# Column attention on one core: x transposed behind v instead of behind the gate, the ring of PSUM banks numbered anew

## What was changed

The transposes and copies of x move from the third step's fills, behind the gate, to the fourth step's, behind v. The item numbers of x, v and the last turns follow the new order, and so do the numbers left out in the last pass. With them v and its group's first turn share a half, so one wait in `mix` is left out. In the last group the third turn moves to ring1, where the three fillers of `tail` wrote; those are gone.

```diff
-        FILLS = {"x": 0, "z0": 4, "z2": 6, "v": 11, "gate": 17}
-        AT_START = {("v", 0): 12, ("x", 1): 11}
-        SKIPPED = [18, 22, 24, 27, 29]
+        FILLS = {"x": 2, "z0": 4, "z2": 6, "v": 10, "gate": 17}
+        AT_START = {("x", 0): 0, ("v", 0): 12, ("x", 1): 11}
+        SKIPPED = [20, 22, 24, 28, 29]
...
-            more = [[("z0", 1)], [("z2", 1)], [("gate", 0), ("x", 2)], [("v", 1)]][k % TPG]
+            more = [[("z0", 1)], [("z2", 1)], [("gate", 0)], [("v", 1), ("x", 2)]][k % TPG]
...
         def turn_item(k):
-            return 9 * (k // TPG) + 14 + 2 * (k % TPG) + k % TPG // 2
+            return 9 * (k // TPG) + 14 + 2 * (k % TPG) + k % TPG // 3
...
                 if t == 0:
                     v_item = fill_item("v", it, kn // TPG)
-                    pe.wait_ge(emptied[place(v_item)], through(it, v_item))
+                    if place(v_item) != place(item):
+                        pe.wait_ge(emptied[place(v_item)], through(it, v_item))
...
                 turn(it, TPI - 1)
-                keep_busy(bank[2], 3)
                 work_read(it, TPI - 3)
```

## The computation

```python
x = _layernorm(x, ln_g, ln_b)               # of swapaxes(_gn(x)): R x S x C
gate = sigmoid(x @ wg + bg)
q, k, v = (x @ wq) * factor, x @ wk, x @ wv # split in 8 heads of 32
aff = einsum('brshc,brthc->brhst', q, k) + bias
w = softmax(aff, axis=-1)
out = einsum('brhst,brthc->brshc', w, v) * gate
out = out.reshape(..., 256) @ wo + bo
return x_in + swapaxes(out, -2, -3)
```

## Baseline

| what | value |
|---|---|
| median of 3 runs | 185.58 us (185.1 to 186.09) |
| profiled execution, its span | 185.08 us, 183.3 us |
| TensorE matmuls busy | 167.1 us (91%) |
| VectorE busy | 131.9 us (72%) |
| ScalarE busy | 98.1 us (54%) |
| GpSimd busy | 78.5 us (43%) |
| chain of waits that ended last | TensorE 65%, VectorE 13%, issue 10% |
| TensorE's waits for VectorE's sum of halves (out_sum) | 2.5 us in 9 times |
| granted clock 176.00 to 178.30, 178.30 to 179.50 us | 1.00, 0.69 |

### One profiled run, no edit

One profiled execution on the slowest core, in us unless ns is written; L12 is line 12 of the kernel. 1 busy time (PEld: TensorE's weight loads), 2 busy tenths in 40 slices (PEclk: granted clock), 3 DMA queues, 4 the chain that ended last, 5 costly groups with the idle time before them and its releaser, 6 DMA issues.

```text
span 183.3 us, 9946 instructions
## 1 busy us (share of the span) xinstructions
PE 167.1 (91%) x4096; PEld 113.5 (62%) x4096; DVE 131.9 (72%) x360; ACT 98.1 (54%) x178; POOL 78.5 (43%) x112
## 2 busy tenths in 40 slices
PE   7799999899999999999999999999999999998761
PEld 2467454575766847667648667577677585775541
DVE  0375966678686886886886869868968777787551
ACT  0303267765855676557658566666575576543400
POOL 8514335727439257355474392574644710010100
PEclk9996699999999999999999999999999999999995
DMA  4930000000010010000100100101001001010011
GB/s 131 251 45 4 2 0 4 0 4 4 5 34 4 4 34 4 19 13 0 29 0 0 29 0 0 29 0 28 0 0 29 0 0 32 4 23 12 0 34 32
DMA packets 3942, 3.85 MB, mean 21 GB/s; under 512 B 1472, under 2 KB 3392, under 8 KB 3920
## 3 DMA queue, kind: packets, MB, share of 16 engines
q1 hardware_dynamic: 3248, 2.69, 6.5%
q10 hardware_dynamic: 640, 0.81, 1.9%
q0 software_dynamic: 32, 0.03, 0.1%
HBM read 1.96 MB, written 1.57 MB: 19 GB/s over the span
## 4 chain that ended last, share of the span: by engine, by line
PE 65%; DVE 13%; issue 10%; DMA 4%; ACT 3%; POOL 2%; ACTq 1%; DVEq 1%; POOLq 0%
PE ring L743 13%; PE scores L891 11%; PE work L830 9%; PE work L814 8%; PE ring L781 7%; PE work L839 5%; PE ring L850 5%; DMA x_sb<-in_x 4%; PE ring L769 3%; DVE att L513 2%; DVE out_sum L536 2%; DVE shifts L573 1%; DVE xn_thrice L624 1%; ACTq L352 1%; POOL xn_thrice L313 1%
## 5 line engine op out<-in xcount | busy, mean ns | idle before, releaser
L564 DVE TENSOR_REDUCE row_max<-scores 128x8 f32<-128x512 f32 x48 | 33.2, 691 | 30.0 <-PE scores L891 29.9
L423 ACT ACTIVATE probsT<-ring 128x512 f32<-128x512 f32 x48 | 28.7, 598 | 37.6 <-PE ring L850 37.5
L573 DVE TENSOR_TENSOR shifts<-scores,row_max 128x512 f32<-128x512 f32 x48 | 33.0, 687 | 1.7
L891 PE MATMUL scores<-z_sb,x_tz 64*64 64x256 f32 x192 | 31.0, 396 | 0.6 <-DVE z_sb L660 0.4
L830 PE MATMUL work<-v_sb,probsT 64*64 64x33 f32 x1504 | 30.6, 218 | 0.4 <-issue 0.4
L891 PE MATMUL scores<-z_sb,x_zt 64*64 64x256 f32 x192 | 30.8, 397 | 0.0
L814 PEld LDWEIGHTS work<-wo_sb,gated 64*64 64x64 f32 x768 | 19.3, 135 | 17.7 <-issue 15.4
L401 ACT ACTIVATE z_sb<-ring 128x512 f32<-128x512 f32 x46 | 25.0, 595 | 7.5 <-PE ring L743 7.5
L830 PEld LDWEIGHTS work<-v_sb,probsT 64*64 64x64 f32 x1504 | 27.7, 135 | 0.8 <-issue 0.5
L291 POOL TENSOR_TENSOR x_sb<-x_sb,out_sum 128x256 f32 (+1 forms) x11 | 8.0, 727 | 45.6 <-DVE out_sum L536 45.6
L814 PE MATMUL work<-wo_sb,gated 64*64 64x64 f32 x768 | 22.2, 226 | 5.0 <-DVE out_sum L536 2.5
(11 more groups left out here) (138 smaller groups left out, 298.4 us busy)
## 6 DMA issues: line engine op xcount, KB each, us to landing
out_y<-x_sb SPq DMA_DIRECT2D x22, 64.0 KB, 2.0
x_sb<-in_x ACTq DMA_DIRECT2D x2, 256.0 KB, 4.7
x_sb<-in_x SPq DMA_DIRECT2D x2, 256.0 KB, 5.8
x_sb<-in_x SPq DMA_DIRECT2D x2, 128.0 KB, 6.3
x_sb<-in_x ACTq DMA_DIRECT2D x2, 128.0 KB, 6.9
out_y<-x_sb SPq DMA_DIRECT2D x4, 32.0 KB, 2.2
wqk_in<-in_L_conv_wq SPq DMA_DIRECT2D x1, 64.0 KB, 7.0
wqk_in<-in_L_conv_wk SPq DMA_DIRECT2D x1, 64.0 KB, 7.0
```

The lines of the kernel that those rows point to most:

```text
L423: nc.scalar.activation(probsT[:, kn % 2, :, :, :].rearrange("p r q s -> p r (q s)"), RING[place(item)][:, :, 0:2 * P], ACT.Exp).then_inc(e ...
L564: nc.vector.reduce_max(maxima, by_head, axis=AXIS.X).then_inc(max_ready, 1)
L573: nc.vector.tensor_tensor(shifts[:, k % 2, :, :, :].rearrange("p q h t -> p h q t"), by_head, maxima.unsqueeze(3).broadcast_to([P, 2, HP, S]),
L891: done = nc.tensor.matmul(scores[r * S:r * S + S, h2, 0:HP * S].rearrange("p (q t) -> p q t", q=HP), X_TOK[h2][rows, b, c:c + S], z_sb[row ...
```

## Measured

The edit saved 1.3% of the run time.

The changed kernel takes 183.5 us (median of 20 runs, 181.43 to 185.63) against 185.56 us for the kernel before (20 runs, 183.81 to 186.66). The ratio is 0.9866 with a 95% interval of 0.9838 to 0.9894, so it is 1.3% or about 2.5 us faster (0.0134 x 185.56). The ratios in this document compare fast executions alone, those within 1.5% of the same kernel's fastest, so a ratio can differ from that of the two medians beside it.

What follows compares the result with a forecast made beforehand. The prediction took TensorE to bound the steady part, so its pauses count. Gains of 2.2 us in the groups and 0.7 us at the end, less 0.2 us for the clock, sum to 2.7 us: 182.9 us, range 181.2 to 185.2.

Steps and rivals of the forecast that it cites:

- the larger term: In the groups: TensorE no longer pauses before v for ScalarE's copy of x; 2.2 us of the 2.7 us forecast.
- v's wait for the copy of x: Before v's first weight load, TensorE idles 0.22 us until ScalarE's second copy of x ends; predicted to go.
- 0.22 us in ten groups, 2.2 us: Before v's fill: the prediction counted TensorE's whole 0.22 us pause as gained in each of ten groups.
- the forecast 2.2: The 2.2 us predicted for the groups, from TensorE's pause before v going in ten of them.
- The end: Last turn and next projection: without the exponential's wait and the fillers, about 0.7 us earlier, with 0.2 us taken back.
- the first step: After the last turn: the next projection waits only for the sum of halves, ending at 172.47; about 0.7 us earlier.
- The 0.2 us taken back for the clock: At the kernel's end: 0.2 us subtracted from the gain because TensorE's clock may fall sooner without fillers.
- The other side: x's later copies delay z0 or the exponential, lower clock costs 0.6 us: 186.2 us; slower by over 0.5%, chance 0.08.

## Looking back

### Why the prediction was right, and where its reason was not

The prediction said 182.9 us, range 181.2 to 185.2, faster with a chance of 0.77. Measured are 183.5 us and a ratio of 0.9866 (0.9838 to 0.9894), some 2.5 us less against 2.7 us forecast. The amount and the direction held; the reason given for the larger term did not.

**The main cause is VectorE's chain in a group's fourth step, which the prediction had put aside.** It reasoned that VectorE has idle time in every group and that only TensorE's visible pause counts. But the first projection of the next group waits for VectorE's sum of halves, and in the kernel before it began only 0.22 us after that sum ended (99.90, 100.12; 0.15 to 0.27 us over ten groups). VectorE's 2.5 us from the tile's row maximum to the sum filled nearly all the time that TensorE left. The change takes x's 0.71 us of transposes from in front of this tile's scores and puts them behind: VectorE starts sooner, TensorE has other work meanwhile, and the projection comes 0.96 us after the sum. Cutting VectorE's chain in that step, with x left behind the gate, gave 0.18 us a group (49.90 to 49.20 us over four groups; the time's ratio of 0.9884 holds something gained at the end too); the change itself gives 0.22 us a group (49.03 us). VectorE's idle time was in another step, the one that x had stretched: 1.62 us before the row maximum of the group's last tile, 0.86 us after the change.

**v's wait for the copy of x: real, and gone, but the smaller part.** The step that failed is "0.22 us in ten groups, 2.2 us" for this wait. It took a pause of TensorE for its worth. With x left where it was and its second copy cut short, the pauses before v fell from 3.1 us to 0.2 us and the time did not move (ratio 1.0006, 0.9963 to 1.0049): TensorE reached the projection sooner and stood there, 0.16 us behind the sum. The groups gained 0.07 us each, the mean of four. That the change gains 0.22 us a group all the same is because x's move removes both waits at once: cutting both chains with x left in place gave 0.27 us. The size came out right for a reason that was a third right, and that is luck. So is part of the sum: in the profiled executions the groups gave 1.60 us of the forecast 2.2 and the end 0.97 us of 0.5, and pauses without a known cause moved both.

**Where the group's gain was seen.** Not in all ten. With the fillers of the end put back into the changed kernel, the first group gained 0.66 us, the second to the fifth next to nothing (0.06 us lost together), and the next six 0.1 to 0.4 us each. The changed kernel itself has the same first group and nearly the same six, but its second to fifth lost 0.47 us together, 0.66 us of it in a pause without a known cause. Why the early groups gain nothing stays open. In the first group half of the gain (0.33 us) came with v's wait alone gone; the kernel before also had x wait 0.4 us for GpSimd there, a wait that is not in the changed kernel's list and that the prediction did not count.

**The end.** The prediction had the projection start right at the end of the sum of halves, 0.7 us sooner. It starts 0.26 us behind it, where it stood 0.81 us behind: the first step failed by the 0.26 us that the projection needs after a sum. Some 0.5 us is what is left. That the end of the profiled execution gained 0.97 us is owed in part to a pause of 0.41 us in the kernel before, which comes and goes between executions (the changed kernel with fillers had 0.33 us of it). The 0.2 us taken back for the clock is not shown either: the last two projections took 1.14 us against 1.03, but over all traces 0.79 to 1.13 us with fillers and 1.04 and 1.14 us without. In the traces either the turn's own half or the missing fillers would have done it alone (0.26 us behind the sum in both cases). The times do not settle the end's share: with the new groups and the old end the ratio is 0.9881, with the whole change 0.9866, and each has an interval of 0.3 to 0.5% to either side.

**The other side.** The forecast named a new pause before z0, behind x's later copies, as the way to a slower kernel. It did not come: TensorE's waits list no such pause in the changed kernel, where x's second copy ended at 102.31 us and z0 began at 102.75. What the forecast put at nothing was the start. In all three traces with the new order the first tile came 0.7 us or more later than in any trace of the old one (27.52 to 28.04 us against 26.24 to 26.78), because TensorE's granted clock rose later. Whether the change brings this about stays open.

### What to carry to other kernels

A pause of an engine is worth only what lies between its end and the next wait: before counting one, look up when the other inputs of the next few instructions are ready, here a sum that ended 0.22 us ahead of its reader. Idle time of an engine counts by step, not by group: VectorE had 1.6 us to spare ahead of the fourth step's chain and nothing inside it. Work without a fixed place, such as a transpose for a later group, paid here where another engine's chain was the longer one, behind the instruction that starts that chain.

### What the runs showed of the hardware

TensorE's granted clock at the start differs between the traces, and a late rise costs nearly as much as this change gains. The clock by stretches, kernel before (us, busy time of each engine, granted clock as a share of full speed, transfers):

```profile
18.00:22.00 4.00, 4.00 (x40) 1.79 (x38) 3.64 (x18) 0.99 (x4) 1.56 (x3) 0.53 0.00 0
22.00:24.00 2.00, 1.64 (x10) 0.82 (x10) 2.00 (x8) 0.57 (x3) 0.39 (x1) 1.00 0.02 4
```

and the changed kernel:

```profile
18.00:22.00 4.00, 3.28 (x22) 1.32 (x20) 3.64 (x18) 0.66 (x2) 1.57 (x3) 0.50 0.00 0
22.00:24.00 2.00, 1.64 (x5) 0.91 (x6) 2.00 (x8) 0.00 (x0) 0.39 (x1) 0.50 0.01 4
24.00:26.00 2.00, 2.00 (x6) 0.64 (x4) 0.17 (x1) 1.09 (x2) 1.45 (x2) 0.50 0.00 0
26.00:28.00 2.00, 1.69 (x35) 1.38 (x35) 0.69 (x1) 1.55 (x3) 0.00 (x0) 0.85 0.00 0
```

In the changed kernel the clock stayed at the lower of its two levels (1.2 GHz) past 24 us. A z product of 512 columns took 1.06 us in place of 0.59, and the first tile came 1.80 us later. TensorE had 0.72 us of idle time between 18 and 22 us here and none in the kernel before, but that does not explain it. In the kernel with the new order and the old end, and in the changed kernel with fillers, TensorE was busy throughout from 16 to 24 us, and the clock still rose only after 24 us; in the kernel with both waits cut, which keeps the old order, it stood still for 1.0 us between 18 and 20 us, and the clock rose before 24 us. The late rise goes with the new order in all eight traces (three late, five early). Whether it does in every execution was not tried: the mean granted clock of whole executions is about as high in the changed kernel (0.943 to 0.976 in 20) as in the kernel before (0.949 to 0.975 in 35).

TensorE also stands still in the middle of a run of equal matmuls, for 0.3 to 1.2 us, and the profile names nothing that it waited for. It does so in some executions and not in others. The longest pauses lie at two places: the mix of the fourth group (0.66 us in the changed kernel, 0.31 us with the old end, 1.21 us with both waits cut) and the mix of the last step (0.41 us in the kernel before, 0.33 to 0.41 us in three more traces). These pauses make single traces uneven by a microsecond. The Trainium skill, Runtime: NRT & Kernel Launch, Instruction fetch mechanics, says that instructions are streamed in blocks and that a taken branch outside the window stops the engine for a fetch. No run here shows that these pauses are such fetches.
